# Two of layer 1's seven K-tiles contracted in three rounded passes, in a new order within the chunk

## What was changed

K-tiles 0 and 1 are no longer contracted in fp32. ScalarE copies the product tile into an fp32r tile `zh` (`round_z`, steps 5 and 8), VectorE subtracts that from the product into `zl` (`split_z`, steps 10 and 15), and TensorE contracts w1h x zh, w1l x zh and w1h x zl in three fp32r passes. The weights are split once at the start. The order of the contractions becomes K-tiles 2, 3, 4, 5, 0, 6, 1, at steps 9, 12, 15, 18, 21, 23, 25; before it was 0 to 6 at steps 7, 10, 13, 16, 19, 22, 25. The steps at which products are made are the same.

```diff
--- before.py
+++ after.py
@@ -54,7 +54,11 @@
 GB = DC * NB
 
 MAKE_AT = (1, 4, 7, 10, 13, 16, 19)
-CONTRACT_AT = (7, 10, 13, 16, 19, 22, 25)
+CONTRACT_AT = (21, 25, 9, 12, 15, 18, 23)
+CONTRACT_ORDER = (2, 3, 4, 5, 0, 6, 1)
+SPLIT = 2
+ROUND_AT = (5, 8)
+REST_AT = (10, 15)
 X1_AT = 27
 X1L_AT = 31
 P1_AT = 34
@@ -111,6 +115,10 @@
 
         e_t = sb("e_t", [P, 5, P])
         z = sb("z", [P, 2, NF + 1, CH])
+        zh = sb("zh", [P, SPLIT, CH], F32R)
+        zl = sb("zl", [P, SPLIT, CH], F32R)
+        w1h = sb("w1h", [P, SPLIT, S], F32R)
+        w1l = sb("w1l", [P, SPLIT, S], F32R)
         x1h = sb("x1h", [P, 2, CH], F32R)
         x1l = sb("x1l", [P, 2, CH], F32R)
         p1acc = sb("p1acc", [P, CH])
@@ -164,6 +172,7 @@
 
         lifted, et_ready, rep_ready = sem("lifted"), sem("et_ready"), sem("rep_ready")
         f_made, f_used = sem("f_made"), sem("f_used")
+        w1_high, w1_split, z_high, z_split = sem("w1_high"), sem("w1_split"), sem("z_high"), sem("z_split")
         x1_relu, x1h_done, x1l_done, l1_free = sem("x1_relu"), sem("x1h_done"), sem("x1l_done"), sem("l1_free")
         p1_done = sem("p1_done")
 
@@ -363,6 +372,13 @@
                 wait(act, w2l_made, k - 2)
                 nc.scalar.copy(bank[:, k % 3, 0:b - a], w2_f[:, a:b]).then_inc(w2_staged, 1)
             act.wait_ge(in_small, 16 * 9)
+            act.wait_ge(w1_summed, 1)
+            nc.scalar.copy(w1h[:, :, :], w1[:, 0:SPLIT, :]).then_inc(w1_high, 1)
+
+            def round_z(f, t):
+                act.wait_ge(f_made, NF * f + t + 1)
+                wait(act, f_used, NF * f)
+                nc.scalar.copy(zh[0:KP * M, t, :], z[0:KP * M, f % 2, t, :]).then_inc(z_high, 1)
 
             def copy_lifted(tile, half):
                 act.wait_ge(lifted, 2 * tile + half + 1)
@@ -438,6 +454,8 @@
                         end_layer1(f)
                     if c >= 0 and c % CPT == 2 and c // CPT + 1 < TILES and g in LIFT_COPY_AT:
                         copy_lifted(c // CPT + 1, LIFT_COPY_AT.index(g))
+                    if f < CHUNKS and g in ROUND_AT:
+                        round_z(f, ROUND_AT.index(g))
                     if f + 1 < CHUNKS and g == REP_AT:
                         copy_rep(f + 1)
                     if c in BATCH_IN:
@@ -468,6 +486,11 @@
                         dve.wait_ge(in_z[f % 2][k], 48 * (f // 2 + 1))
                 nc.vector.tensor_tensor(z[0:rows, f % 2, t, :], e_rep[0:rows, :], z[0:rows, f % 2, t, :], ALU.mult
                                         ).then_inc(f_made, 1)
+
+            def split_z(f, t):
+                dve.wait_ge(z_high, SPLIT * f + t + 1)
+                nc.vector.tensor_tensor(zl[0:KP * M, t, :], z[0:KP * M, f % 2, t, :], zh[0:KP * M, t, :].bitcast(F32),
+                                        ALU.subtract).then_inc(z_split, 1)
 
             def make_x1l(f):
                 dve.wait_ge(x1h_done, f + 1)
@@ -551,6 +574,9 @@
                                         ).then_inc(p2_done, 1)
 
             dve.wait_ge(in_small, 16 * 9)
+            dve.wait_ge(w1_high, 1)
+            nc.vector.tensor_tensor(w1l[:, :, :], w1[:, 0:SPLIT, :], w1h[:, :, :].bitcast(F32), ALU.subtract
+                                    ).then_inc(w1_split, 1)
             for c in range(-1, CHUNKS):
                 f = c + 1
                 for g in range(GB):
@@ -559,6 +585,8 @@
                         scale_add_bank(ct, v_banks(ct).index(k))
                     if f < CHUNKS and g in MAKE_AT:
                         make_f(f, MAKE_AT.index(g))
+                    if f < CHUNKS and g in REST_AT:
+                        split_z(f, REST_AT.index(g))
                     if f < CHUNKS and g == X1L_AT:
                         make_x1l(f)
                     if f < CHUNKS and g == P1_AT:
@@ -591,14 +619,23 @@
                 last.then_inc(lifted, 1)
 
             def contract(f, t):
-                rows = F_ROWS[t]
-                pe.wait_ge(f_made, NF * f + t + 1)
-                if t == 0:
+                rows, turn = F_ROWS[t], CONTRACT_ORDER.index(t)
+                if turn == 0:
                     pe.wait_ge(w1_summed, 1)
                     wait(pe, l1_free, f)
                     wait(pe, x1l_done, f)
-                nc.tensor.matmul(l1_acc[:, :], w1[0:rows, t, :], z[0:rows, f % 2, t, :],
-                                 start=(t == 0), stop=(t == NF - 1)).then_inc(f_used, 1)
+                if t < SPLIT:
+                    pe.wait_ge(w1_split, 1)
+                    pe.wait_ge(z_split, SPLIT * f + t + 1)
+                    ops = [(w1h, zh), (w1l, zh), (w1h, zl)]
+                    for k, (w, x) in enumerate(ops):
+                        last = nc.tensor.matmul(l1_acc[:, :], w[0:rows, t, :], x[0:rows, t, :], start=False,
+                                                stop=(turn == NF - 1 and k == 2))
+                else:
+                    pe.wait_ge(f_made, NF * f + t + 1)
+                    last = nc.tensor.matmul(l1_acc[:, :], w1[0:rows, t, :], z[0:rows, f % 2, t, :],
+                                            start=(turn == 0), stop=(turn == NF - 1))
+                last.then_inc(f_used, 1)
 
             def layer2_bank(c, j, k):
                 ct = c * DC + j
```

## What the kernel has to compute

```python
def _cin_layer(x0, xk, W, b):
    out = jnp.einsum('bhd,bmd,shm->bsd', xk, x0, W) + b[None, :, None]
    return jax.nn.relu(out)
x1 = _cin_layer(x0, x0, W1, b1)      # 128 maps, W1 is 128 x 39 x 39
x2 = _cin_layer(x0, x1, W2, b2)      # 128 maps, W2 is 128 x 128 x 39
z = jnp.concatenate([x1.sum(-1), x2.sum(-1)], axis=-1)
h = jnp.concatenate([z, dense_ctx], axis=1)
h = jnp.maximum(h @ W_top1 + b_top1, 0.0)
h = jnp.maximum(h @ W_top2 + b_top2, 0.0)
y = h @ W_top3
```

## The kernel as it stood

| | |
|---|---|
| median of 3 runs | 1197.11 us (1195.21 to 1202.99) |
| the profiled execution: its own time, span | 1199.68 us, 1197.9 us |
| PE busy | 1119.7 us, 93% of the span |
| DVE busy | 945.3 us, 79% |
| ACT busy | 797.1 us, 67% |
| POOL busy | 841.8 us, 70% |
| mean granted TensorE clock | 0.999 |

### Its profile

One profiled execution on the slowest core, in us unless ns is written; L12 is line 12 of the kernel. 1 busy time (PEld: TensorE's weight loads), 2 busy tenths in 40 slices (PEclk: granted clock), 3 DMA queues, 4 the chain that ended last, 5 costly groups with the idle time before them and its releaser, 6 DMA issues.

```text
span 1197.9 us, 17552 instructions
## 1 busy us (share of the span) xinstructions
PE 1119.7 (93%) x4499; PEld 828.2 (69%) x4499; DVE 945.3 (79%) x2851; ACT 797.1 (67%) x2710; POOL 841.8 (70%) x951
## 2 busy tenths in 40 slices
PE   0079999999999999999999999999999999999998
PEld 0047777777777777777776567767777677776687
DVE  2048888898898889888888468898888988884787
ACT  4037777767777777776776567767677677774674
POOL 6755878788777978778777367788787764443354
PEclk9999999999999999999999999999999999999999
DMA  5186467665967487656886248773786658762342
GB/s 170 41 187 136 91 147 168 133 133 107 192 136 147 91 169 170 134 109 129 172 149 136 40 85 195 149 151 71 147 176 128 131 104 186 155 141 53 66 86 48
DMA packets 73516, 154.47 MB, mean 129 GB/s; under 512 B 14339, under 2 KB 27525, under 8 KB 73414
## 3 DMA queue, kind: packets, MB, share of 16 engines
q0 software_dynamic: 28272, 85.81, 40.0%
q1 hardware_dynamic: 45142, 67.53, 21.3%
HBM read 66.26 MB, written 3.81 MB: 58 GB/s over the span
## 4 chain that ended last, share of the span: by engine, by line
PE 83%; DVE 7%; POOL 3%; DMA 2%; issue 2%; ACT 2%; SPq 0%; DVEq 0%; ACTq 0%
PE bank L616 63%; PE l_acc L600 15%; DVE acc L509 3%; POOL emb L290 3%; PE misc L636 2%; DMA z<-e_rows 1%; ACT prod L396 1%; DVE t_sum L517 1%; PE misc L639 1%; DVE p2acc L527 1%; DVE p L550 0%; DMA e_rows<-e_t 0%; DVE x1l L474 0%; DVE t_sum L521 0%; ACT l_acc L383 0%
## 5 line engine op out<-in xcount | busy, mean ns | idle before, releaser
L396 ACT ACTIVATE prod<-bank,emb 128x128 f32<-128x128 f32 x2552 | 720.8, 376 | 319.2 <-PE bank L616 316.7
L509 DVE SCALAR_TENSOR_TENSOR acc<-bank,emb,acc 128x128 f32<-128x128 f32 x2184 | 614.6, 344 | 150.7 <-PE bank L616 149.6
L616 PE MATMUL bank<-w2h,x1h 128*128 128x512 f32 (+1 forms) x1280 | 539.9, 422 | 9.4 <-DVE acc L509 7.1
L616 PE MATMUL bank<-w2l,x1h 128*128 128x512 f32 (+1 forms) x1280 | 495.0, 387 | 0.0
L616 PE MATMUL bank<-w2h,x1l 128*128 128x512 f32 (+1 forms) x1280 | 469.5, 429 | 1.5 <-ACT prod L396 1.5
L290 POOL DMA_INDIRECT emb<-tbl,idx x312 | 309.6, 992 | 82.4 <-issue 76.0
L616 PEld LDWEIGHTS bank<-w2h,x1h 128*128 128x128 f32 x1280 | 240.9, 188 | 116.5 <-issue 58.9
L616 PEld LDWEIGHTS bank<-w2h,x1l 128*128 128x128 f32 x1280 | 240.7, 188 | 88.2 <-issue 34.8
L310 POOL TENSOR_TENSOR tree<-prod 128x640 f32<-128x640 f32 x127 | 239.4, 1885 | 85.6 <-DMA prod<-prod 85.6
L616 PEld LDWEIGHTS bank<-w2l,x1h 128*128 128x128 f32 x1280 | 241.0, 188 | 62.5 <-issue 23.3
L301 POOL DMA_DIRECT2D prod<-prod x127 | 124.8, 982 | 176.3 <-ACT prod L396 176.2
(11 more groups left out here) (77 smaller groups left out, 277.4 us busy)
## 6 DMA issues: line engine op xcount, KB each, us to landing
prod<-prod POOLq DMA_DIRECT2D x127, 640.0 KB, 5.7
z<-e_rows SPq DMA_DIRECT2D x160, 234.0 KB
z<-e_rows SPq DMA_DIRECT2D x192, 78.0 KB
emb<-tbl,idx POOLq DMA_INDIRECT x312, 2.7
z<-e_rows SPq DMA_DIRECT2D x32, 156.0 KB
prod<-w_by_h SPq DMA_DIRECT2D x3, 832.0 KB, 8.3
e_rows<-e_t SPq DMA_DIRECT2D x8, 256.0 KB, 4.5
wt<-w_top SPq DMA_DIRECT2D x2, 512.0 KB, 10.2
```

Of the source, the lines that this page charges most:

```text
L396: last = nc.scalar.activation(prod[:, ct % P_RING, i, n * S:(n + 1) * S], bank[:, (ct * NB + k) % RING, n * S:(n + 1) * S], ACT.Copy, scal ...
L509: nc.vector.scalar_tensor_tensor(dst, src, scale, dst if step else b2_row[:, :], ALU.mult, ALU.add).then_inc(v_step, 1)
L616: last = nc.tensor.matmul(out_bank[:, 0:b - a], x, w[:, a:b], start=(n == 0), stop=(n == 2))
```

## A guess before measuring

The prediction took TensorE to bound the steady stretch: 1197 us, minus 11 for cheaper passes, plus 127 for waits (4.1 us a chunk, 31 chunks), minus 4 filled by other work, gave 1309 us, range 1265 to 1335.

## Measured

New time over old: 1.1199, so slower.

The changed kernel takes 1339.94 us (median, 1336.66 to 1344.83) against 1196.89 us before: a ratio of 1.1199, 95% interval 1.1174 to 1.1223, or 143 us more. The profiled execution has a span of 1334.4 us, 136.5 us above that of before. The busy time of TensorE rose by only 17 us (1119.7 to 1137.2); its share of the span fell from 93% to 85%. The Trainium skill says in "Trainium Kernel Development and Optimization", Performance Expectations, that matmul busy time is a bad metric for how close a kernel is to roofline. This trace agrees that it misleads: it is 17 us up while the passes became 10 us cheaper.

A forecast was written before the change was run, and what follows sets the result against it.

The forecast's parts named there:

- TensorE bounds the steady stretch and any new wait is lost for good: Steady stretch: the chain lies 83% on TensorE, which hardly idled, so each new wait adds its full length.
- a three-pass contraction saves about 0.17 us: K-tiles 0 and 1: 0.69 us in three passes against 0.86 in fp32, two per chunk, 32 chunks, minus 11 us.
- the step that let VectorE's two subtractions fit into its idle time: Each chunk: two subtractions of about 0.6 us pitch on VectorE were said to fit mostly into its idle time.
- The order in VectorE's queue sets the waits, not its load: VectorE makes a product only after its own bank of that step; no slack changes this order; waits 4.1 us a chunk.
- steps 15 and 18: Contractions there wait for the products of steps 13 and 16: about 1.3 us and 1.2 us a chunk.
- the size of the wait ahead of step 9: Product of step 7 comes 1.95 us after its bank, TensorE has 0.69 us to fill: about 1.3 us wait.
- step 12: The contraction there waits for the product of step 10: about 0.3 us a chunk.
- The prologue: The start of the kernel, set by gathers, was said to stay as it was.
- Other work of TensorE fills some of the waits: Lifts and MLP on TensorE were said to fill perhaps 4 us of the 127 us of waits.

## Afterwards

### Why the time rose, and by more than was predicted

The change made the kernel 143 us slower (1196.89 to 1339.94 us), and the main cause is TensorE waiting for VectorE's products. The change moved the first four contractions of a chunk to within two steps of the products that feed them: products of steps 7, 10, 13 and 16 are contracted at steps 9, 12, 15 and 18, where a product used to have six steps. The waits of TensorE for these products were zero in the steady stretch before and sum to 118.4 us, 106 times, after. Moving only order and steps, with all contractions in fp32 and no added work, gave 1322.0 us; keeping the added work and moving the contractions of these products back to steps 13, 16, 19 and 21 gave 1196.17 us.

- **That TensorE bounds the steady stretch and any new wait is lost for good:** right. A chunk from first bank to first bank grew on average from 33.52 to 38.01 us (the two with the MLP apart), by 4.49 us. In these chunks the waits add 4.68 us and slower contractions behind them 0.41; the passes take 0.33 off, and shorter waits ahead of banks about 0.2.
- **That a three-pass contraction saves about 0.17 us:** right, 0.86 to 0.70 us, 62 times, 10 us. The expected gain is real and was swamped. With the contractions moved away from their products it was used up by nine waits at step 21 (9.2 us) and a start 2.4 us later. The nine are the chunks in which VectorE's subtraction of step 15 took 3.0 to 3.6 us instead of 0.68. So the step that let VectorE's two subtractions fit into its idle time did not hold everywhere either.
- **The order in VectorE's queue sets the waits, not its load:** right for steps 15 and 18. They were forecast at 1.3 and 1.2 us and measured 1.30 and 1.16. Moving one subtraction of 0.6 us behind its product took the wait at step 18 from 1.16 to 0.58 us and the kernel from 1339.94 to 1322.06 us.
- **The step that failed is the size of the wait ahead of step 9.** The forecast, 1.3 us, let VectorE begin the bank of step 7 about 0.2 us after TensorE ended it, as in the kernel before. The wait measured 1.83 us on average. Before, TensorE's contraction at step 7 (0.86 us) stood ahead of this bank, and in the typical chunk VectorE was there 0.57 us early. The change moves that contraction away, so the bank is ready sooner and VectorE is late: it begins 0.42 us after the bank's end in the typical chunk, 1.2 us in the seven chunks behind a fold of a tile's sum, and 0.64 us on average. In one chunk it makes eight multiply-adds without a pause (693.45 to 695.60). With the product made ahead of its bank, so that only this lag is left, the wait was still 0.60 us. The 0.5 us a chunk that were missing come to 16 us over 31 chunks; step 12 gave 3 back (0.21 instead of 0.3).
- **The restart behind a wait was missing from the sum.** A contraction that follows a wait held TensorE for 0.95 to 0.98 us instead of 0.86: 0.41 us a chunk, 13 us.
- **The prologue does not stay.** The new order starts with K-tile 2. Before, TensorE contracted K-tile 0 at 60.6 us, while it waited for the transfer of the others; now it begins at 67.8 us, and the first bank of layer 2 starts 2.7 us later (78.44 against 75.73). About 1.2 us of that is the transfer that VectorE's next products wait for: they begin at 66.37 us against 65.22.
- **Other work of TensorE fills some of the waits:** right in direction. The two chunks with the MLP grew by only 1.5 and 2.1 us.

The forecast, 1309 us, was 31 us short. In the profiled executions the waits sum to 140 us, where it had 127 less 4 that other work fills: 17 us more. The restarts add 13, the start 3 and the passes 1 that they did not save; TensorE's waits ahead of its banks fell by 6 (8.6 to 2.9 us). That makes about 28 us, against 24.5 by which the growth of the span, 136.5 us, exceeds the forecast one, 112; the difference is not itemised. The medians lie 6.5 us further apart than the two profiled executions, one of which was 2.8 us above its median and the other 3.7 below. The range reached only to 1335 us, because every term had been taken at its undisturbed value: lags and restarts can only lengthen a wait, and the range should have leaned that way.

### What to carry to other kernels

Before an operation is moved, count the distance from producer to consumer in the order of both queues, with everything that stands ahead of the producer: here a bank of 1.04 us and a subtraction of 0.6 us ahead of a product cost more than ten times what the cheaper passes gave. A lag read from the old trace holds only as long as the order around it does: ask what the moved operation had been hiding. Where the consumer is the engine that bounds the kernel, the distance must cover the producer's lag too, and that is read from the stretch: an engine whose groups follow one another without a bracketed wait is behind. Among equal operations of one engine, the one that the bounding engine needs goes first.

### What the runs showed of the hardware

The mean granted TensorE clock fell from 0.999 to 0.994 (0.989 to 0.994 over the executions of the changed kernel, lowest in the longest, 1344.83 us). In the changed kernel it dropped for short stretches behind long waits. One of them (TensorE's timeline, then busy time and granted clock of two windows):

```profile
655.22 0.39 PE L653 MATMUL bank<-w2h,x1l 128*128 128x512 f32 x1
657.88 1.10 PE L636 MATMUL l_acc<-z,w 117*128 117x512 f32 x2 [2.27 <-DVE z L487]
...
660.02 0.63 PE L653 MATMUL bank<-w2l,x1h 128*128 128x512 f32 x1
```
```profile
655.00:660.00 5.00, 2.73 (x9) 0.90 0.94 216
659.00:663.00 4.00, 4.00 (x12) 0.57 0.35 89
```

After a wait of 2.27 us the passes start 0.43 us apart instead of 0.23 until 662.2 us: the clock is at the lower of its two levels, 1.2 GHz. Four such stretches behind the start (near 200, 500, 660 and 985 us) cost about 6.5 us together, worked out from the granted clock of their windows (0.93 over 25 us twice, 0.97 over 50 us twice); they are part of the mean times above. Before, the clock stood at 1.00 from 110 to 1190 us. The Trainium skill, "TensorE: Matmul & The Clock Gate", Part 1: The HAM clock gate, tells of a gate that sets this clock by how busy the array has been, and lists two states, 1.2 and 2.4 GHz. The two pitches here, 0.43 and 0.23 us, agree with two such states. Each of the four began within 1.5 us behind one of the longest waits (2.25 to 2.28 us of idle, ahead of the contractions at 200.98, 504.97, 657.88 and 981.87 us); behind three others of that length (353.54, 830.43 and 1134.30 us) the clock stayed. That these waits set it off is read from the order in time and was not tried by itself.

The slower contraction behind a wait, 0.95 to 0.98 us instead of 0.86, showed in every run with such waits, in fp32 alone too (0.97 at step 15 with only the order changed). What makes it is open; it was not separated.

Some of VectorE's operations on two SBUF tiles took far longer than their usual time. The subtraction `zl<-z,zh` took 0.68 us as a rule and up to 3.62, and in the kernel before the addition `t_sum<-acc` took up to 3.67 (median 0.77). Those of 2.9 us and more, of these two kinds, end 0.56 us behind the end of GpSimd's `tree<-prod` in every one of these traces. VectorE's product `z<-e_rep,z`, whose `e_rep` lies in PSUM, never took more than 0.71 us, though it began during such an addition 67 times in the kernel before. What holds the others up was not tried by itself.
